# Attention with row maxima: two units' maxima interleaved, exponentials sixteen, later twelve steps behind, values made early, no zero products at the turns

## The diff under test

The order of the maxima over units 0 and 1 becomes a table by chunk (`OPENING`); from unit 2 on it is as before. The exponentials begin at step 16 in place of 11, and four steps (25, 35, 45, 55) do two exponential steps, after which they run 12 behind. The values' chunks 0 to 2 and the second weights are made in the opening instead of at steps 9 to 18; the ring's start order is two banks longer. The four zero products at the turns are gone. `OUT_B` is 71 for 70, `turn` and `w_turn` move by a step.

```diff
-LEAD = 3
-FIRST_E = 8 + LEAD
-LAST = STEPS + FIRST_E
+OPENING = ((0, 0), (1, 0), (0, 1), (0, 2), (1, 1), (0, 3), (1, 2), (1, 3))
+FIRST_E = 16
+DOUBLE = (25, 35, 45, 55)
+LAST = STEPS + FIRST_E - len(DOUBLE)
 PROBS = 3
-OUT_A, OUT_B = 66, 70
+OUT_A, OUT_B = 66, 71
-TURN_FILL = 4
-RING_START, RING = (1, 0, 1, 0), (7, 1, 0)
+RING_START, RING = (1, 0, 1, 0, 1, 0), (7, 1, 0)
-SIDE = {8: ("keys", (1, 3)), 9: ("value", 0), 10: ("value", 1), 12: ("value", 2), 14: ("value", 3),
-        18: ("second", 0), 21: ("turn", ROT), 24: ("turn", TURN), 27: ("turn", LATENT), 54: ("turned_query", 0),
-        72: ("w_turn", 0)}
+OPENING_SIDE = (("query", 1), ("keys", (1, 0)), ("keys", (0, 1)), ("keys", (0, 2)), ("keys", (1, 1)), ("keys", (0, 3)),
+                ("value", 0), ("keys", (1, 2)), ("keys", (1, 3)), ("value", 1), ("second", 0), ("value", 2))
+SIDE = {18: ("value", 3), 21: ("turn", ROT), 23: ("turn", TURN), 27: ("turn", LATENT), 54: ("turned_query", 0),
+        73: ("w_turn", 0)}
+def max_at(t):
+    if t < 2 * len(OPENING):
+        unit, kc = OPENING[t // QT]
+    else:
+        unit, kc = divmod(t // QT, NC)
+    return unit, kc, t % QT
+def last_max(unit):
+    return max(t for t in range(STEPS) if max_at(t)[0] == unit)
+def exps_at(i):
+    first = i - FIRST_E + len([n for n in DOUBLE if n < i])
+    return [j for j in range(first, first + 1 + (i in DOUBLE)) if 0 <= j < STEPS]
...
@@ TensorE
-                def start_work(i):
+                def opening_work(i):
                     if i == 0:
+                        side("query", 1)
                         less_keys(1, 0)
                     elif i == 1:
+                        side("keys", (1, 0))
+                        less_keys(1, 1)
                         pe.wait_ge(x_loaded[2], 16)
                         project_keys(2)
-                        less_keys(1, 1)
+                    elif i == 2:
                         side("keys", (0, 1))
                         less_keys(2, 0)
+                    elif i == 3:
                         project_keys(3)
...
+                    elif i == 7:
+                        side("keys", (1, 1))
+                        side("keys", (0, 3))
+                    elif i == 9:
+                        side("value", 0)
+                    elif i == 10:
+                        side("keys", (1, 2))
+                    elif i == 11:
+                        side("keys", (1, 3))
+                    elif i == 12:
+                        side("value", 1)
+                    elif i == 13:
+                        side("second", 0)
+                    elif i == 14:
+                        side("value", 2)
...
+                def exps_and_fills(j, t):
+                    first = j % 8 == 0
+                    if t is not None and first:
+                        both_fills(t)
+                    if first:
+                        pe.wait_ge(max_set, 8 * (j // 8 + 1))
                     for g in range(2):
-                            if first and g == 0:
-                                for _ in range(TURN_FILL):
-                                    zero_product(b)
-                                pe.wait_ge(max_set, 8 * (j // 8 + 1))
-                            exp_fill(j, g, 0, b)
+                        b = next_bank()
+                        exp_fill(j, g, 0, b)
+                        if t is not None and not first:
+                            mm = max_fill(t, 1 - g)
+                            if g == 1:
+                                mm.then_inc(r_full, 1)
+                        exp_fill(j, g, 1, b)
...
+                for i in range(LAST):
+                    if i < STEPS:
+                        max_wait(i)
+                    if i < FIRST_E:
+                        both_fills(i)
+                        opening_work(i)
+                    for n, j in enumerate(exps_at(i)):
+                        exps_and_fills(j, i if i < STEPS and n == 0 else None)
                     if i in SIDE:
                         side(*SIDE[i])
@@ VectorE
                 for i in range(STEPS):
                     max_step(i)
-                    if i % 8 == 0 and i:
-                        turn_max(i // 8 - 1)
-                    if i % 8 == 7:
-                        unit_max(i // 8)
+                    for unit in range(NP):
+                        if i == last_max(unit) + 1:
+                            turn_max(unit)
+                        if i == last_max(unit):
+                            unit_max(unit)
```

More of the change, by code:

```diff
@@ L268, in slots_before @@
         def slots_before(kind, what):
-            early = [("keys", (0, 1)), ("keys", (0, 2)), ("keys", (1, 0)), ("keys", (0, 3)), ("query", 1), ("keys", (1, 1)),
-                     ("keys", (1, 2))]
             n = 0
-            for entry in early:
+            for entry in OPENING_SIDE:
                 n += 1
@@ L276, in slots_before @@
                     return n
-            for i in range(8, LAST):
-                if FIRST_E <= i < FIRST_E + STEPS:
+            for i in range(FIRST_E, LAST):
+                for j in exps_at(i):
                     n += 2
-                    if (kind, what) == ("exps", i - FIRST_E):
+                    if (kind, what) == ("exps", j):
                         return n
@@ L521, in max_fill @@
                 def max_fill(t, g):
-                    unit, s = divmod(t, 8)
-                    kc, qt = divmod(s, QT)
+                    unit, kc, qt = max_at(t)
                     rows = slice(g * HALF, g * HALF + ROWS)
@@ L528, in max_wait @@
                 def max_wait(t):
-                    unit, s = divmod(t, 8)
-                    kc, qt = divmod(s, QT)
+                    unit, kc, qt = max_at(t)
+                    first = kc == 0 and qt == 0
                     if t == 0:
@@ L536, in max_wait @@
                         pe.wait_ge(ring_read, slots_before("keys", (unit, kc)))
-                    if unit == 1 and s == 0:
+                    if unit == 1 and first:
                         pe.wait_ge(ring_read, slots_before("query", 1))
@@ L542, in max_wait @@
                         pe.wait_ge(q_loaded, 16 * 2 * len(RUNS))
-                    if s == 0 and unit - QUICK in [units.start for units in LOADS]:
+                    if first and unit - QUICK in [units.start for units in LOADS]:
                         n = [units.start for units in LOADS].index(unit - QUICK)
                         pe.wait_ge(k_loaded[n], 16 * 2 * len(RUNS))
-                    if unit == TURNING and s == 0:
+                    if unit == TURNING and first:
                         pe.wait_ge(t_loaded, 16 * 2 * len(RUNS))
@@ L612, in start_work @@
                         side("keys", (0, 1))
                         less_keys(2, 0)
+                    elif i == 3:
                         project_keys(3)
-                    elif i == 2:
+                    elif i == 4:
                         less_keys(2, 1)
-                    elif i == 3:
+                    elif i == 5:
                         side("keys", (0, 2))
                         less_keys(3, 0)
-                    elif i == 4:
+                    elif i == 6:
                         less_keys(3, 1)
-                        side("keys", (1, 0))
-                    elif i == 5:
+                    elif i == 7:
+                        side("keys", (1, 1))
@@ L624, in start_work @@
                         side("keys", (0, 3))
[L625 to L628, removed]
+                    elif i == 9:
+                        side("value", 0)
+                    elif i == 10:
                         side("keys", (1, 2))
[L631 to L638, removed]
-                    for g in range(2):
-                        if 0 <= j < STEPS:
-                            b = next_bank()
-                            if first and g == 0:
-                                for _ in range(TURN_FILL):
-                                    zero_product(b)
-                                pe.wait_ge(max_set, 8 * (j // 8 + 1))
-                            exp_fill(j, g, 0, b)
-                        if i < STEPS and not first and j >= 0:
-                            mm = max_fill(i, 1 - g)
@@ new lines, in opening_work, with both_fills @@
+                    elif i == 11:
[6 more added lines that the diff above has]
+                        side("value", 2)
+                def both_fills(t):
+                    max_fill(t, 0)
+                    max_fill(t, 1).then_inc(r_full, 1)
+                def exps_and_fills(j, t):
[4 more added lines that the diff above has]
+                        pe.wait_ge(max_set, 8 * (j // 8 + 1))
+                    for g in range(2):
+                        b = next_bank()
+                        exp_fill(j, g, 0, b)
+                        if t is not None and not first:
+                            mm = max_fill(t, 1 - g)
@@ L649, in _ @@
                             if g == 1:
```

(26 more changed lines are left out.)

## The computation

```python
query = qt_c + qt_r                      # 16 heads of 8 dims, latent part and rotated part
key = kt_c + kt_r
attn = jnp.einsum('bhqd,bhkd->bhqk', query, key) / scale      # 2048 x 2048 per head
attn = jax.nn.softmax(attn, axis=-1)
out = jnp.einsum('bhqk,bhkd->bhqd', attn, value)
x = _layernorm(x + out @ Wo_w + Wo_b)
x = _layernorm(x + _L0_ffn_ref(x, weight, bias))              # block-quantised 128 x 128 product
```

## Baseline

| | before |
|---|---|
| median of 3 runs | 146.51 us (145.99 to 146.95) |
| the profiled execution | 145.71 us, span of its slowest core 143.9 us |
| spans of the 8 cores | 142.7 to 143.9 us, granted clock 0.967 to 0.980 |
| TensorE busy | 123.1 us (85%) |
| VectorE busy | 104.8 us (73%), of it 64 maxima (L810) 75.6 us |
| ScalarE busy | 89.7 us (62%), of it 128 exponentials (L729) 68.4 us |
| TensorE, zero products (L373) | 19.1 us in 73, warm-up and end fillers included |
| TensorE, values (L469) | 4 chunks, 1.09 us each in the chain of waits |

### Profiler output for the unedited kernel

The page is one execution under the profiler, slowest core; times in us unless marked ns, Lnnn a source line. Parts: engine busy times, 40 slices in busy tenths (PEclk is TensorE's granted clock), DMA queues, the critical chain, the costliest instruction groups (busy, mean ns, idle before and its releaser), DMA issues.

```text
span 143.9 us, 3139 instructions; the slowest of 8 cores (142.7 to 143.9 us)
## 1 busy us (share of the span) xinstructions
PE 123.1 (85%) x1178; PEld 50.4 (35%) x1178; DVE 104.8 (73%) x191; ACT 89.7 (62%) x174; POOL 37.3 (26%) x121
## 2 busy tenths in 40 slices
PE   7968687899999999989799899899899989998040
PEld 2544233364535332333233233234233323363020
DVE  3146456797688669588989989988976886079953
ACT  4035567646793988599399499499499498700010
POOL 7200000060024006187862502502701721102000
PEclk9999999999999999999999999999999999999955
DMA  4983332247998300000002300000000000000001
GB/s 118 136 285 120 83 108 80 83 132 155 128 138 91 126 5 2 0 5 2 0 7 52 101 14 0 0 0 5 2 0 5 0 0 5 0 0 0 2 0 36
DMA packets 4244, 7.28 MB, mean 51 GB/s; under 512 B 722, under 2 KB 2914, under 8 KB 4134
## 3 DMA queue, kind: packets, MB, share of 16 engines
q1 hardware_dynamic: 4230, 7.09, 22.8%
HBM read 5.65 MB, written 1.43 MB: 49 GB/s over the span
## 4 chain that ended last, share of the span: by engine, by line
PE 45%; DVE 19%; ACT 17%; POOL 6%; issue 5%; DMA 5%; SPq 0%; POOLq 0%; DVEq 0%; ACTq 0%
ACT probs L729 11%; PE ps L573 10%; DVE pmax L810 9%; PE ps L556 7%; PE ps L525 6%; DMA x_sb<-xT 5%; PE ps L373 5%; PE ps L417 4%; PE ps L469 3%; ACT k_bf L694 3%; PE ps L476 2%; ACT KS L698 1%; POOL QS L1034 1%; ACT outT L734 1%; PE ps L389 1%
## 5 line engine op out<-in xcount | busy, mean ns | idle before, releaser
L810 DVE TENSOR_REDUCE pmax<-ps 128x2 f32<-128x1024 f32 x64 | 75.6, 1216 | 17.5 <-PE ps L525 17.5
L729 ACT ACTIVATE probs<-ps 128x512 f32<-128x512 f32 x128 | 68.4, 605 | 15.8 <-PE ps L556 15.4
L573 PE MATMUL ps<-probs,VS 128*9 128x256 f32 x512 | 39.5, 381 | 2.9 <-ACT outT L734 2.6
L525 PE MATMUL ps<-KS,QS 51*128 51x512 bf16 x128 | 35.2, 383 | 3.3 <-DVE pmax L810 2.3
L556 PE MATMUL ps<-QS,KS 51*128 51x256 bf16 x256 | 36.9, 273 | 0.4 <-POOL QS L1034 0.4
L556 PEld LDWEIGHTS ps<-QS,KS 51*128 51x128 bf16 x256 | 13.7, 94 | 30.7 <-issue 15.4
L373 PE MATMUL ps<-warm 128*128 128x512 bf16 x73 | 19.1, 404 | 1.0 <-DVE warm L777 1.0
L1020 POOL TENSOR_TENSOR mparts<-negm,zeros 128x4 bf16<-128x4 f32 x8 | 1.7, 213 | 66.5 <-DVE negm L817 66.5
L1034 POOL COPY QS<-mrows 3x64 bf16<-3x64 bf16 x64 | 14.8, 232 | 6.5 <-DVE mrows L824 3.3
L525 PEld LDWEIGHTS ps<-KS,QS 51*128 51x128 bf16 x128 | 10.3, 93 | 10.5 <-DVE pmax L810 4.7
L573 PEld LDWEIGHTS ps<-probs,VS 128*9 128x9 f32 x512 | 7.9, 88 | 17.0 <-ACT probs L729 10.4
(11 more groups left out here) (125 smaller groups left out, 93.3 us busy)
## 6 DMA issues: line engine op xcount, KB each, us to landing
k_parts<-k_bf SPq DMA_DIRECT2D x8, 120.0 KB
late_sb<-w_late SPq DMA_DIRECT2D x1, 579.5 KB, 11.4
KS<-k_parts SPq DMA_DIRECT2D x6, 96.0 KB
KS<-k_parts SPq DMA_DIRECT2D x2, 288.0 KB
x_sb<-xT SPq DMA_DIRECT2D x2, 256.0 KB, 7.2
x_sb<-xT SPq DMA_DIRECT2D x1, 512.0 KB, 9.5
tab_sb<-tables SPq DMA_DIRECT2D x1, 512.0 KB, 13.0
KS<-k_parts SPq DMA_DIRECT2D x2, 192.0 KB
```

Source lines behind the costliest of these rows:

```text
L525: return pe.matmul(bank(R0 + 2 * (t % 2) + g), QS[rows, unit, qt * P:(qt + 1) * P], KS[rows, unit, kc * CH:(kc + 1) * CH], start=True, sto ...
L573: mm = pe.matmul(ps[tile * QUAD:tile * QUAD + VW, PVB, 0:SQ], VS[:, 2 * pairs + half, 2 * unit + g, :], probs[:, j % PROBS, g, half * SQ:( ...
L729: act.activation(probs[:, j % PROBS, g, :], bank(b), ACT.Exp, scale=INV_TEMP).then_inc(ring_read, 1)
L810: dve.tensor_reduce(pmax[:, unit % 2, 2 * qt:2 * qt + 2, kc], ps[:, b:b + 2, :], AX.X, ALU.max).then_inc(r_used, 1)
```

## Measured

Run time went down by 6.8%.

| | before | after |
|---|---|---|
| median time | 146.25 us (4 runs, 145.92 to 146.95) | 136.47 us (4 runs: three of 136.44 to 136.47, one of 140.75) |
| ratio after to before | | 0.9324, 95% interval 0.9277 to 0.9371 |
| the profiled execution | 145.71 us, span 143.9 us | 136.44 us, span 134.6 us |
| last product with the values ends | 125.57 us | 116.11 us |
| TensorE busy | 123.1 us (85%) | 116.9 us (87%) |

What follows compares the result with a forecast made beforehand. The prediction took VectorE's maxima to set the pace, TensorE close behind. From sixteen maxima at 35.8 us, loop and tail terms ended the products at 118.2 against 125.57, so 146.5 became 139.2 us, range 136.8 to 142.6.

Steps and rivals of the forecast that it cites:

- The turn's bubble: At each unit turn VectorE idles behind four zero products; roughly 1.0 us a unit, expected to vanish with the later exponentials.
- the opening's hole: VectorE's 3.44 us wait for unit 0's second chunk; unit 1's first chunk fills most, sixteen maxima done at about 35.8 us.
- the price list of the main loop: From sixteenth to last maximum: 48 maxima 55.2 us, turns 3.0, last value and turned products 3.2, double steps 4.4, stalls 2.0.
- the double steps: Four loop steps with two exponential steps each cost VectorE about 1.1 us apiece, 4.4 us, as ScalarE needs 1.09 per pair.
- The last value and the three turned products: Work left in the main loop, said to add 3.2 us.
- unforeseen stalls: Allowance of 2.0 us in the main loop for stalls not foreseen, GpSimd's rotation among them.
- the six turns: Unit changes in the main loop, priced at 0.5 us each, 3.0 us in all.
- The tail: After the last maximum: twelve pairs of exponentials, 13.1 us, and 1.5 us for the last values.
- The base: Time before the change: products ending at 125.57 us, whole kernel 146.5 us, from which the 7.4 us gain was subtracted.
- The way to a slower kernel: Unit 2's keys late (wanted at 36, not 41 us), double steps starving VectorE, clock falling: about 148.5 us; slower had 0.04.

## Review

### Why the prediction had the way and the cause right and the size too small

The main cause of the 9.8 us is the turn from one unit to the next: exponentials 12 steps behind in place of 11, together with no zero products. These two edits alone, on the kernel before, took 137.92 us against 146.2, which is 8.3 us. The rest of the change brought the last 1.5 us.

- **The turn's bubble of about 1.0 us a unit would vanish: right.** Late units followed each other every 10.82 to 10.86 us before and every 9.75 to 9.78 us with 12 steps of lag and no zero products, as forecast (9.7); one that held a side job as well took 11.28 and 10.25 us. Neither half does it. Taking out the zero products at 11 steps of lag gave 147.35 us, no gain (ratio 1.0046), since the first exponential products wait for GpSimd's copies of the maxima in any case (they began 0.14 us behind the last one), and TensorE's clock fell to 0.56 behind the longer wait. Adding the step of lag with the zero products kept gave 145.37 us, 0.9 us gained, since four zero products (0.97 us) then hold the exponential products back themselves, the copies having ended 0.4 us ahead of them. Together the two give 8.3 us, far from the sum of that small loss and that small gain.
- **Interleaving would fill the opening's hole: right, if 0.6 us late.** The wait of 3.44 us ahead of the third maximum became 0.95 us, and sixteen maxima ended at 36.40 us, for 35.8 forecast. With the maxima of the first two units in sequence, and six zero products that kept TensorE's clock up, the new kernel took 139.65 us, so the interleaving is worth 3.2 us. The change of the turns alone reaches 137.92 us with the old opening, so all that the change does besides the turns nets only 1.5 us, interleaving included.
- **The step that failed is the price list of the main loop, the double steps and the side jobs in it above all.** The prediction added up 67.8 us from the sixteenth maximum to the last; VectorE took 64.5 us (36.40 to 100.93), 3.3 us less. A double step does two exponential steps at once, and each was priced at 1.1 us of starved VectorE, 4.4 for four, because ScalarE needs 1.09 us for a pair of exponentials. The gaps behind the four were 1.35, 0.46, 0.46 and 0.62 us, 2.9 in all. With the double steps taken out VectorE was 1.1 us sooner at the place of the first and only 0.4 to 0.55 us at each of the other three. So the price held for one of four. Why the others cost half of it is open; that the ring's three banks and the maximum in hand absorb the rest is a reading of the code that no run tested. Without the double steps the kernel took 137.61 us, 1.1 us more than with them, where by the prediction's price they would have been neutral. The last value and the three turned products in the loop were priced 3.2 us and left gaps of 0.64, 0.30 and 0.68 us, 1.6 in all. For unforeseen stalls stood 2.0 us, where GpSimd's rotation held up one transposition by 1.05 us, against 0.23 or less at the other turns of the loop, so 0.8 more. Against that, with the maxima at the 1.15 us forecast (55.2 in all), 4.0 us are left for the six turns and not the 3.0 priced. These differences (1.5, 1.6, 1.2 and 1.0 the other way) make the 3.3 us.
- **The tail was a little under-priced**: 15.2 us from the end of the maxima to the end of the products, for 14.6. It had been 15.2 us before as well, so the later start costs nothing there: the wait from the last maximum to the last unit's first exponential products, 4.2 us in both kernels, has four older exponential steps in it instead of three.
- **The base cost another 0.8 us.** The end of the products was read from an execution of 145.71 us but subtracted from a median of 146.5. The sum's own error is 2.1 us (118.2 against 116.11: 0.6 late into the loop, 3.3 less in it, 0.6 more behind it). With the 0.8, less 0.2 us of a longer stretch behind the products, it makes the miss of 2.7 us (139.2 against 136.47), and the time fell 0.3 us below the range.
- **The way to a slower kernel did not come about.** It needed unit 2's stored keys to land late, the double steps to starve VectorE and the clock to fall without the zero products. The keys did not hold the maxima up: the five behind the transposition at 37.97 us ran without a gap (5.90 us). The granted clock of the new kernel stayed at 0.9 or more up to the last three of 40 slices. The fear of the clock was still sound: without the zero products at the old lag it fell to 0.56, and with the maxima of the opening in sequence to 0.50.

What stays open is how the remaining 1.5 us divide between early values, the 16 steps of lag and the double steps; only the interleaving (3.2 us inside the new kernel, with the order of the picked keys that belongs to it) and the double steps (1.1 us) were taken out one by one, and such parts do not add, as the turns show.

### What to carry to other kernels

A filler on a queue is free only while it stands inside a wait that something else sets. When the wait is taken away, the filler must go in the same edit: here either half alone showed almost nothing (147.35 and 145.37 us), and both together 8.3 us. Look at a boundary for every wait that ends there and not only for the last: before the change GpSimd's copies ended at 81.38 us and the zero products at 81.60 us, so the removal of one left the other in charge. Count every boundary, the first too: seven intervals were shorter, by 8.0 us. Price an extra piece of work by the idle time that it leaves on the engine that sets the pace, and not by its own length: four double steps of 1.09 us of ScalarE's work cost VectorE 2.5 us. Take the base and the chain from the same execution.

### What the runs showed of the hardware

- With the maxima of the opening in sequence, two short waits of TensorE, 0.64 and 0.83 us with work between them, preceded a fall of its granted clock to 0.50 to 0.55 (the level of 1.2 GHz) from 34 to 40 us on core 3; six of eight cores ended with a mean of 0.93. Cores 2 and 5 had the same waits in the same execution and kept 1.00 there, so one core's trace says little of the others. The Trainium skill, page "TensorE: Matmul & The Clock Gate", section "A second HAM failure mode: psum-queue depth-cycling", tells of a kernel in which many small idles between groups of matmuls made the clock swing; this trace agrees, though with few idles: on core 3 TensorE was busy for 2.53 of the 4 us ahead of the fall, and the clock fell again, to 0.61 and 0.53, from 44 to 48 us.
- Six zero products in those waits (0.82 us for three) kept the clock at 0.966 or more on all eight cores of all four executions and brought 4.0 us (143.67 to 139.65).
- At a granted clock of 0.56, eight products with the values took 0.97 us in the chain of waits in place of 0.55.
